# Eight of 391 gathered tiles are fetched by SyncE row by row instead of by GpSimd, and tile places are computed for a longer ring

**Profiler page.** One profiled execution on the slowest core, in us unless ns is written; L12 is line 12 of the kernel. 1 busy time (PEld: TensorE's weight loads), 2 busy tenths in 40 slices (PEclk: granted clock), 3 DMA queues, 4 the chain that ended last, 5 costly groups with the idle time before them and its releaser, 6 DMA issues.

```text
span 966.7 us, 27297 instructions
## 1 busy us (share of the span) xinstructions
PE 782.1 (81%) x5970; PEld 583.7 (60%) x5975; DVE 700.6 (72%) x2326; ACT 375.4 (39%) x810; POOL 487.1 (50%) x609
## 2 busy tenths in 40 slices
PE   4687667788769999996189889989888888888877
PEld 3254333345449999995167667667666666655545
DVE  7899999977735544355167777776778878878885
ACT  5654678978930000023054444433433332222100
POOL 2135433320038200101677777777777777777772
PEclk9799999977869999998589999999999999999999
DMA  4133456974420000125922112211111222211113
GB/s 126 32 93 105 126 147 154 158 147 116 114 52 2 2 1 1 34 61 152 320 56 53 53 52 53 53 52 52 54 52 52 55 52 52 54 52 52 53 53 89
DMA packets 64859, 73.38 MB, mean 76 GB/s; under 512 B 12805, under 2 KB 53180, under 8 KB 64670
## 3 DMA queue, kind: packets, MB, share of 16 engines
q1 hardware_dynamic: 48366, 37.31, 15.2%
q0 software_dynamic: 16432, 35.29, 14.2%
HBM read 43.85 MB, written 8.22 MB: 54 GB/s over the span
## 4 chain that ended last, share of the span: by engine, by line
PE 38%; DVE 22%; issue 13%; DVEq 8%; DMA 8%; POOL 7%; ACT 3%; SPq 1%; POOLq 0%; ACTq 0%
PE ps L1207 16%; PE ps L1284 13%; POOL CT L665 7%; DVE ohbuf L825 5%; DVE CT L969 5%; DMA CT<-h_dram,src_col 5%; PE ps L1110 5%; DVE CT L972 3%; DVEq L972 3%; DVE u L825 3%; PE ps L1263 2%; DVEq L128 2%; DMA CT<-stage 2%; DVEq L969 2%; DVE ohbuf L820 2%
## 5 line engine op out<-in xcount | busy, mean ns | idle before, releaser
L665 POOL DMA_INDIRECT CT<-h_dram,src_col x391 | 370.2, 947 | 125.6 <-issue 104.3
L1284 PE MATMUL ps<-CT 128*128 128x256 f32 x1180 | 302.5, 405 | 64.0 <-DVE CT L969 33.0
L1284 PEld LDWEIGHTS ps<-CT 128*128 128x128 f32 x1180 | 203.1, 191 | 157.6 <-issue 140.9
L972 DVE SCALAR_TENSOR_TENSOR CT<-ps,dlP,CT 128x256 f32<-128x256 f32 x580 | 279.7, 482 | 4.4
L969 DVE COPY CT<-CT 128x128 f32 x590 | 147.8, 250 | 123.9 <-PE ps L1284 61.9
L1444 ACT COPY CT<-ps 128x256 f32<-128x256 f32 x200 | 77.7, 388 | 305.3 <-PE ps L1284 302.0
L1110 PE MATMUL ps<-ohbuf 128*128 128x400 bf16 x395 | 105.4, 377 | 36.6 <-DVE ohbuf L825 17.0
L1207 PE MATMUL ps<-u,CT 128*128 128x192 bf16 x1250 | 105.0, 247 | 1.5 <-DVEq L934 0.9
L1207 PEld LDWEIGHTS ps<-u,CT 128*128 128x128 bf16 x1250 | 103.0, 98 | 2.8 <-DVEq L898 1.2
L1382 ACT CAST stage<-ps 128x800 bf16<-128x800 f32 x100 | 82.3, 823 | 52.1 <-PE ps L1110 48.1
L1263 PE MATMUL ps<-CT 128*128 x800 | 95.8, 278 | 6.8 <-ACT CT L1444 4.6
(11 more groups left out here) (187 smaller groups left out, 663.0 us busy)
## 6 DMA issues: line engine op xcount, KB each, us to landing
CT<-stage SPq DMA_DIRECT2D x200, 100.0 KB, 3.3
u<-types_dram POOLq DMA_DIRECT2D x49, 128.0 KB, 3.5
CT<-h_dram,src_col POOLq DMA_INDIRECT x391, 2.5
coef_dram<-coef_out POOLq DMA_DIRECT2D x49, 64.0 KB, 3.7
CT<-coef_dram SPq DMA_DIRECT2D x1, 3048.0 KB, 12.8
out<-CT SPq DMA_DIRECT2D x4, 256.0 KB
ohbuf<-x SPq DMA_DIRECT2D x3, 320.0 KB, 4.4
x_dram<-ohbuf SPq DMA_DIRECT2D x3, 320.0 KB, 2.4
```

Of the source, the lines that this page charges most:

```text
L665: pool.indirect_dma_start(out=gring[:, (j + 1) % GRING, :], out_offset=None, in_=h2_dram, in_offset=bass.IndirectOffsetOnAxis(ap=src_col[: ...
L972: dve.scalar_tensor_tensor(kpair[:, u, :, :], nodes.unsqueeze(1).broadcast_to([P, BASES, WIN]), dl, coef_flat[:, ds(tiles * -BASES + NT * ...
L1284: pe.matmul(ps[:, ds(summed.place(counts[u][0], RING), 1), 0:WIN * BASES], gpair[:, u, :], kpair[:, u, :, :].rearrange("p b d -> p (b d)") ...
```

**Starting point.**

| what | value |
|---|---|
| time, median of 3 runs | 965.45 us (961.57 to 965.59) |
| span of the profiled execution | 966.7 us |
| PE busy | 782.1 us (81%) |
| DVE busy | 700.6 us (72%) |
| POOL busy | 487.1 us (50%) |
| the gathers, POOL L665 | 391, 370.2 us busy, mean 947 ns, landing after 2.5 us |
| the copies, DVE L969 | 590, 147.8 us busy, mean 250 ns |
| the coefficients, DVE L972 | 580, 279.7 us busy, mean 482 ns |
| the multiplications of pairs, PE L1284 | 302.5 us busy, mean 405 ns |

**Computes.**

```python
W_rel = jnp.einsum('rb,bio->rio', w_comp, weight)      # 64 types from 16 bases
h_all = jnp.einsum('ni,rio->nro', x, W_rel)
msg = h_all[src, etypes] * norm                         # norm = edge weight
agg = jax.ops.segment_sum(msg, dst, num_segments=x.shape[0])
out = relu(agg + h_bias + x @ loop_weight)              # x here is relu(layernorm(...)), called h2 below
```

**Modification.** GpSimd gathers 383 tiles instead of 391. It now waits for its own landings, on 16 semaphores in turn, and counts each in `gathered` eight gathers later. SyncE no longer passes landings on: it loads the first 1,024 source indices as a row, reads them eight at a time into registers, and starts one DMA of 512 bytes for each row of tiles 7 to 0, into eight places of their own behind the ring (there is a ninth, at place 64, for the last tile of GpSimd). When all have landed it adds 8 to `gathered`. VectorE's place for a tile, which was the count modulo 64, becomes (count + 1) - 64 * min((count + 1) / 64, 6), in five register operations.

```diff
+LAG, TURNSTILES = 8, 16
+BY_SP = 8
+SHIFT_T = BY_SP - 8 + 1
+ROUNDS = (NT + SHIFT_T) // GRING
+BY_POOL = NT - BY_SP
+    def landing(self, total):
+        moved = self.alu(total, SHIFT_T, ALU.add)
+        full = self.alu(moved, GRING.bit_length() - 1, ALU.logical_shift_right)
+        full = self.alu(full, ROUNDS - 1, ALU.min)
+        full = self.alu(full, GRING, ALU.mult)
+        return self.engine.snap(self.alu(moved, full, ALU.subtract), donate=True, min_val=0, max_val=GRING + BY_SP)
...
-        gring = carve2(GRING * FEAT).rearrange("p (r f) -> p r f", r=GRING)
+        gring = carve2((GRING + BY_SP + 1) * FEAT).rearrange("p (r f) -> p r f", r=GRING + BY_SP + 1)
+        src_row = stage_f[0:1, 0:BY_SP * P].bitcast(I32)
...
             sp.dma_start(h2[:], h2_dram.rearrange("(g p) f -> p g f", p=P)).then_inc(h2_in, 16)
+            sp.dma_start(src_row, src[0:BY_SP * P].unsqueeze(0)).then_inc(src_in, 16)
...
-            with sp.Fori(0, NT // GRING) as k:
-                for i in range(GRING):
-                    sp.wait_ge(g_in[i], (k + 1) * 16)
-                    sp.sem_inc(gathered, 1)
-            for i in range(NT % GRING):
-                sp.wait_ge(g_in[i], 16 * (NT // GRING + 1))
-                sp.sem_inc(gathered, 1)
+            row_at = [sp.alloc_register(f"row{i}") for i in range(8)]
+            sp.wait_ge(src_in, 16)
+            for tile in range(BY_SP - 1, -1, -1):
+                place = GRING + BY_SP - tile
+                for first in range(0, P, 8):
+                    sp.load(row_at, src_row[:, tile * P + first:tile * P + first + 8])
+                    for i in range(8):
+                        row = sp.snap(row_at[i], min_val=0, max_val=N - 1)
+                        sp.dma_start(gring[first + i:first + i + 1, place, :],
+                                     h2_dram[ds(row, 1), :]).then_inc(rows_got, 16)
+            sp.wait_ge(gathered, BY_POOL)
+            sp.wait_ge(rows_got, 16 * P * BY_SP)
+            sp.sem_inc(gathered, BY_SP)
...
-                pool.indirect_dma_start(out=gring[:, (j + 1) % GRING, :], out_offset=None, in_=h2_dram,
+                pool.indirect_dma_start(out=gring[:, (j + 1 + SHIFT_T) % GRING, :] if j < BY_POOL - 1 else gring[:, GRING, :],
+                                        out_offset=None, in_=h2_dram,
                                         in_offset=bass.IndirectOffsetOnAxis(ap=src_col[:, tile:tile + 1], axis=0)
-                                        ).then_inc(g_in[j % GRING], 16)
+                                        ).then_inc(g_in[j % TURNSTILES], 16)
+            def pass_on(j):
+                pool.wait_ge(g_in[j % TURNSTILES], 16 * (j // TURNSTILES + 1))
+                pool.sem_inc(gathered, 1)
             for j in range(GRING):
                 gather(j)
-            for first in range(GRING, NT, GSTEP):
-                last = min(first + GSTEP, NT) - 1
+                if j >= LAG:
+                    pass_on(j - LAG)
+            for first in range(GRING, BY_POOL, GSTEP):
+                last = min(first + GSTEP, BY_POOL) - 1
...
                 for j in range(first, last + 1):
                     gather(j)
+                    pass_on(j - LAG)
+            for j in range(BY_POOL - LAG, BY_POOL):
+                pass_on(j)
...
-                    dve.tensor_copy(gpair[:, u:u + 1, :], gring[:, ds(pairs.place(total, GRING), 1), :]).then_inc(pair_in, 1)
+                    dve.tensor_copy(gpair[:, u:u + 1, :], gring[:, ds(pairs.landing(total), 1), :]).then_inc(pair_in, 1)
```

More of the change, by code:

```diff
@@ L90 @@
 GSTEP = 4
+LAG, TURNSTILES = 8, 16
[3 more added lines that the diff above has]
+BY_POOL = NT - BY_SP
+assert BY_POOL == ROUNDS * GRING - SHIFT_T
 BATCH = 5
@@ L392, in build @@
         coef_st = [sem(f"coef_st{b}") for b in range(HALVES)]
-        passed = sem("passed")
         deg_done = sem("deg_done")
@@ L424, in build @@
         h2_copied = sem("h2_copied")
-        g_in = [sem(f"g_in{i}") for i in range(GRING)]
+        g_in = [sem(f"g_in{i}") for i in range(TURNSTILES)]
         gathered = sem("gathered")
+        src_in = sem("src_in")
+        passed = sem("passed")
+        rows_got = sem("rows_got")
         pair_in = sem("pair_in")
```

**Effect.** The kernel now needs 9.3% more time.

The changed kernel takes 1054.22 us (1053.14 to 1055.37) against 965.52 us for the kernel before on the same chip: ratio 1.0925, interval 1.090 to 1.095, about 89 us longer.

The account below looks back on a forecast made before the run. VectorE's instruction queue, not GpSimd's gathers, was taken to set the pace inside the loop. 94 - 57 - 10 = 27 us longer gave about 993 us, put at 988 us as some operations hide; range 960 to 1,045 us.

Parts of the forecast that it names:

- GpSimd only looks like the bound, its ten microseconds buy one at most: Relational stage: VectorE hardly waits for GpSimd's gathers, so removing 8 of them (10 us) saves at most about one microsecond.
- the landing at 953.8 us: End of GpSimd's gathers: the last starts at 950.23 us, takes 1.09 us and lands 2.5 us later, at 953.8 us.
- Passing landings on eight gathers late: GpSimd: passing each landing on 8 gathers (10 us) later costs nothing much, as VectorE is that far behind until the last ten tiles.
- Four more register operations a pair are 94 us of work in VectorE's queue: VectorE's instruction queue: a tile's place takes five operations instead of one, 590 x 4 x 0.04 = 94 us added.
- 57 us of waits for TensorE, and 10 more, will absorb most of it: VectorE after 500 us: most of 57 us waiting for TensorE and 5 to 10 us other idle time absorb the addition, leaving 27 us.
- 0.45 us for a row, done at 936 us, just in time: SyncE's 1,024 row transfers: 0.45 us each with loads and range registers, ending at 936 us, just before tile 7 is wanted.
- 0.57 us a row and an end at 1,060 us: SyncE's row transfers, the second risk: at 0.57 us a row they would end at 1,060 us.
- the milder case: SyncE's row transfers at the estimated 0.45 us a row, ending at 936 us, before tile 7 is wanted.
- the prediction's own sum for VectorE: VectorE's queue: 94 us added, less 57 and 10 us absorbed, makes 27 us longer, about 993 us.

**Why the prediction was right in direction and wrong in size.**

- **Main cause.** The change brought two costs, each of which alone makes the kernel 80 to 95 us slower, and they run side by side, so they do not add up. The longer computation of a tile's place in VectorE's instruction queue, alone in the kernel before, gave 1058.6 us against 964.1 us. SyncE's 1,024 row transfers, with the short computation put back, gave 1056.0 us. With the rows taken out of the changed kernel and the long computation kept it took 1045.6 us, with both out 965.3 us. In the changed kernel SyncE is the one that ends last, by 9.4 us.

- **"GpSimd only looks like the bound, its ten microseconds buy one at most": right.** With 383 gathers instead of 391, and neither of the two costs, the time was 965.3 us against 964.1 us (ratio 0.9998). GpSimd gathers without a gap, but VectorE takes the last tile at 955.7 us, and it landed at 953.0 us. (The prediction had the landing at 953.8 us: it counted the 2.5 us from the end of the gather, the trace counts them from its start.) Passing landings on eight gathers late cost nothing either.

- **"Four more register operations a pair are 94 us of work in VectorE's queue": right as a mechanism, and near in size.** VectorE works in 59 turns of ten pairs. When nothing holds it up, a turn took it 7.71 us in the kernel before and 9.45 us in the changed one, 103 us more in all. The first copies of two turns that follow each other, in the kernel before and then in the changed kernel without the row transfers:

```profile
847.17 0.30 DVE L969 COPY CT<-CT 128x128 f32 x1 [0.79 <-PE ps L1284]
...
854.89 0.23 DVE L969 COPY CT<-CT 128x128 f32 x1 [0.80 <-PE ps L1284]
```

```profile
845.15 0.23 DVE L995 COPY CT<-CT 128x128 f32 x1 [1.05 <-PE ps L1310]
...
854.59 0.23 DVE L995 COPY CT<-CT 128x128 f32 x1 [1.06 <-PE ps L1310]
```

- **"57 us of waits for TensorE, and 10 more, will absorb most of it": the step that failed.** It brought the sum from 94 down to 27 us. About 20 us were absorbed, not 67, and it was the same in three kernels with different amounts of added work:

| kernel | median turn, us | mean turn, us | added in 59 turns, us | longer by, us | absorbed, us |
|---|---|---|---|---|---|
| before | 7.71 | 8.03 | | | |
| before, with two additions more for each place | 8.52 | 8.54 | 48 | 28.4 | 19 |
| changed, without the row transfers (one run) | 9.45 | 9.45 | 103 | 80 | 23 |
| before, with the five operations for each place | 9.67 | 9.67 | 116 | 94.5 | 21 |

  The mean is over 54 turns from about 505 us on. In the kernel before it is 0.32 us above the median, 19 us in 59 turns: so much did VectorE really wait for others, and in the three slower kernels next to nothing of it is left. Most of the 57 us that the profile put down to TensorE were the time of VectorE's own queue. Of these 96 idle times after 500 us, 57 are the 0.17 to 0.19 us before a second pair (10 us), and nearly all the others, 38 at the start of a turn, last 0.79 us or more; the first 0.79 us of each, 30 us in all, are the loop's branch, the load of the turn's word (305 ns) and the register operations behind it. About 17 us are left. In the changed kernel the two kinds are 0.44 and 1.05 us long, under three names.

- TensorE's idle time is no sign of the bound either. It was idle for 1.50 us before each turn without a group (the product with the bases after eight windows) in the kernel before, put down to VectorE; with VectorE copying from one fixed place, its queue relieved, and the whole kernel at 960.9 us, it was idle just as long (after 500 us 32 such times, 48 us in all, in either kernel):

```profile
844.05 5.00 PE L1284 MATMUL ps<-CT 128*128 128x256 f32 x20 [1.50 <-DVE CT L969]
850.55 5.04 PE L1284 MATMUL ps<-CT 128*128 128x256 f32 x20 [1.50 <-DVE CT L969]
```

```profile
840.93 5.00 PE L1310 MATMUL ps<-CT 128*128 128x256 f32 x20 [1.51 <-DVE CT L995]
847.44 5.04 PE L1310 MATMUL ps<-CT 128*128 128x256 f32 x20 [1.52 <-DVE CT L995]
```

  In the kernel before, TensorE starts a turn at 850.55 us, and VectorE had finished the first two pairs of that turn at 848.44 us. It was TensorE's own queue that was busy in between, with branches, register operations and the load of two registers:

```profile
L1274 PEldq TENSOR_LOAD <-tab_sum x59: 532/537/548, 486.4 to 947.9; - x59
```

  So each of the two engines has a pace of its own, set in part by its queue, and VectorE had about 20 us in hand.

- The Trainium skill, Advanced Engine Details and Errata, Sequencer Loop, says that a sequencer pushes an engine instruction into a queue but executes a control instruction itself. The trace agrees: in the changed kernel without the row transfers, register operations stand one after another, each 0.03 to 0.05 us behind the last, and one of the next instruction's begins at 847.09 us, within the copy that runs from 846.93 to 847.16 us. That much overlap there is, but it was used up: 0.17 us of the 1.44 us for two pairs already lay open before the change.

- **"0.45 us for a row, done at 936 us, just in time": wrong, and this was the second failure.** A row took 0.543 us and the last was issued at 1,033 us. The transfer instruction was less than half of it, 238 ns, as foreseen from a one-row issue of 258 ns. Not priced was the load of eight indices into registers, 783 ns, or 98 ns a row. Two operations of 44 and 29 ns come to it, and the rest, 543 - 238 - 98 - 73 = 134 ns, lies between the instructions. The forecast had named 0.57 us a row and an end at 1,060 us as a risk; this nearly happened, but the predicted time was put on the milder case.
- The Trainium skill, DMA: Bandwidth & Descriptors, section Latency and other measured facts, gives about 600 ns as the floor of such a load. Here a load of eight registers on SyncE took 752 ns at the least, above that floor, but the load of two registers on TensorE took 537 ns and that of one on VectorE 305 ns at the median, below it; the measured times are what counts.

- **The number.** 988 us was forecast with a range to 1,045 us, 1054.2 us was measured. With 20 us absorbed in place of 67, the prediction's own sum for VectorE would have been 965 + 94 - 20 = 1,039 us, against 1045.6 us measured without the row transfers. With 0.543 us a row the last is issued at 1,033 us, and the 21 us from there to the end give 1,054 us, whatever VectorE does. The upper bound of 1,045 us lay between the two.

**What to carry to other kernels.**

Where an engine's instructions are short (0.22 and 0.48 us here) and their addresses are computed at run time, count the register operations of its queue as work of that engine; a small gap of constant length that comes back before every second group (0.17 us before, 0.44 us after), under changing names, is the queue's own time and no slack. Neither the name of a wait nor an idle engine behind shows the slack: compare the turn that nothing holds up with the mean turn (7.71 and 8.03 us, 19 us in all), or take the work out and measure. Work handed to an idle queue needs a price per item with its register loads in it: 1,024 rows at 0.543 us were 556 us, in place of eight gathers of 1.25 us.

**What the runs showed of the hardware that was not expected.**

- The time of register arithmetic depends on how it is fused, not only on the number of operations: two additions fused took 47 ns, about as much as one alone (45 ns); groups with the five operations of a place took 199 to 332 ns. The time between queue instructions comes on top: the fused pair of additions lengthened VectorE's turn by 81 ns for each of its ten pairs.
- A load of eight registers from on-chip memory took 783 ns on SyncE, over three times the issue of a one-row transfer with a computed address (238 ns). A load of two registers on TensorE took 537 ns, one of a single register on VectorE 305 ns.
- TensorE's granted clock was 1.00 between 543 and 860 us in the kernel before (the level of 2.4 GHz throughout) and averaged 0.91 between 860 and 940 us in the changed kernel, part of the time at the lower level, after TensorE had been idle more often, waiting for VectorE's coefficients (103 us after 500 us, against 27 us in the kernel before). It had little part in the loss: VectorE's turn was 9.45 us in the median and in the mean there, and from its last copy to the end it was 11.0 us in both kernels (955.7 to 966.7 and 1042.8 to 1053.8 us).
